# Reciprocals at the head of a group of heads, and the last core of attention put in another order

### What does this kernel compute?

```python
# first f: attention, 16 heads of 32, rotary q and k, causal
qkv = (x @ w_qkv).reshape(B, T, 3, NH, HD)
scores = jnp.einsum('bqhd,bkhd->bhqk', q, k) / math.sqrt(HD)
scores = jnp.where(causal, scores, -jnp.inf)
attn = jax.nn.softmax(scores, axis=-1)
out = jnp.einsum('bhqk,bkhd->bqhd', attn, v)
return out.reshape(B, T, D) @ w_o
# second f: attention with latent projections, then a mixture of experts
h = x + attention(rmsnorm(x, ln1_w), ...)
out = h + moe(rmsnorm(h, ln2_w), ...)   # one shared expert, the best 2 of 7 routed ones
```

### Which lines change?

The reciprocals of a group's sums move to the first 15% of the next group's steps, and the products with V 2% ahead. In the last attention core the load of the first rows (EF) moves a group ahead, the first squares (EQ 0) to the head of the third group, the second squares and rows (EQ 1, EN 1) behind the last output, and three of four steps of two output tiles ahead of the third product with V.

```diff
--- before.py
+++ after.py
@@ -140,6 +140,8 @@
         if kind in (0, 3):
             turned = [("WT", p)] if starts and kind == 3 else []
             steps = turned + y[3] + own + quarters("V", c, 3) + ([("HS", f)] if ends else [])
+            if not starts:
+                steps = [("EF",)] + steps
             if load:
                 steps[3:3] = load[4]
                 steps[7:7] = load[5]
@@ -165,7 +167,7 @@
                 return (quarters("LAT", p, 1) + quarters("LAT", p, 0) + q + keys[:4] + written + k + keys[4:])
             return quarters("LAT", p, 0) + q + keys[:4] + written + keys[4:] + k
         if not starts:
-            return [("EL",)] + [room] * AHEAD_AT[0] + [("EQ", 0)] + [room] * AHEAD_AT[1] + [("EN", 0)] + [room] * AHEAD_AT[2]
+            return [("EQ", 0)] + [room] * AHEAD_AT[0] + [("EN", 0), ("EL",)] + [room] * AHEAD_AT[1]
         if kind == 3:
             return rows_of_group(n + 4) + rows_of_group(n + 5)
         return [("WO", c)] + [("XT", p, k) for k in range(CT)] + rows_of_group(n + 4) + quarters("V", p, 0)
@@ -179,10 +181,9 @@
         steps += rows_of_group(n + 5) + rows_of_group(n + 6) + quarters("V", p, 1)
     else:
 
-        steps += [room] * AHEAD_AT[3] + [*(("XT", p, k) for k in range(CT)), ("EQ", 1)] + [room] * AHEAD_AT[4]
+        steps += [room] * AHEAD_AT[3] + [("XT", p, k) for k in range(CT)] + [room] * AHEAD_AT[4]
         for k in range(CHUNKS):
             steps += [("EW", k), room]
-        steps += [("EN", 1)]
     return steps
 
 
@@ -239,14 +240,14 @@
 
     steps = []
     if n > 0:
-        steps += [(0.0, ("O", n - 1)), *((0.05 + (0.08 if n % NG else 0.04) * t, ("I", n - 1, t)) for t in range(TT))]
+        steps += [(0.0, ("O", n - 1)), *((0.05 * t, ("I", n - 1, t)) for t in range(TT))]
     if n % NG > 0:
         steps += [(0.45, ("CL", n - 1))]
     if n + 1 < groups:
         steps += [(S_AT[0] + S_AT[1] * (3 * h + part), ("S", n + 1, h, part)) for h in range(GH) for part in range(3)]
     for j, (first, apart) in enumerate(((0.08, 0.03), (0.22, 0.04), (0.42, 0.03), (0.58, 0.03))):
         steps += [(first + apart * h, ("ST", n, j, h)) for h in range(GH)]
-    steps += [(share, ("PV", n, j)) for j, share in enumerate((0.37, 0.55, 0.74))]
+    steps += [(share, ("PV", n, j)) for j, share in enumerate((0.35, 0.53, 0.72))]
     if n + 2 < groups:
         steps += [(T_AT[n % NG], ("T", n + 2, 0)), (T_AT[n % NG] + 0.02, ("T", n + 2, 1))]
     if n + 1 < groups:
@@ -269,14 +270,18 @@
                 yield values.pop(0)
     yield from [("T", 1, 0), ("T", 1, 1), ("M", 0)]
     groups = NG * cores
+    f, last = cores - 1, groups - 1
     for n in range(groups):
-        yield from merged(head_group(n, groups), projections_between(n // NG, n % NG, cores))
-    f, n = cores - 1, groups - 1
-    yield "O", n
+        for step in merged(head_group(n, groups), projections_between(n // NG, n % NG, cores)):
+
+            if step == ("PV", last, 2):
+                yield from quarters("Y", f, 0)[:3] + quarters("Y", f, 1)[:3]
+            yield step
+    yield from [("O", last), ("EQ", 1), ("EN", 1)]
     for t in range(TT):
-        yield "I", n, t
+        yield "I", last, t
     for t in range(TT):
-        yield from quarters("Y", f, t)
+        yield from quarters("Y", f, t)[3 if t < 2 else 0:]
     yield "HS", f
 
 
@@ -570,10 +575,14 @@
                         sp.dma_start(summed[s * T:(s + 1) * T, :].rearrange("(t p) c -> p t c", p=P), rows[:, :, :])\
                           .then_inc(h_stored, 16)
 
+                def load_first():
+
+                    sp.wait_ge(h_stored, stores_of_h(max(opened(blocks)[:Ahead.OPENINGS]) + 1))
+                    sp.wait_ge(*middle.full(("XT", cores - 1, CT - 1)))
+                    sp.dma_start(normed[:, :, :], h_out[opened(blocks)[0]:opened(blocks)[0] + 1, :, :].rearrange(in_rows, p=P)).then_inc(qkv_in, 16)
+
                 def load_ahead():
 
-                    sp.wait_ge(h_stored, stores_of_h(max(opened(blocks)[:Ahead.OPENINGS]) + 1))
-                    sp.dma_start(normed[:, :, :], h_out[opened(blocks)[0]:opened(blocks)[0] + 1, :, :].rearrange(in_rows, p=P)).then_inc(qkv_in, 16)
                     for which in ("qT", "kT"):
                         sp.wait_ge(*middle.full((which, NG * cores - 1)))
                     for n, of in enumerate(shared):
@@ -586,6 +595,8 @@
                       .then_inc(turn_in, 16)
 
                 for step, *which in order:
+                    if step == "EF":
+                        load_first()
                     if step == "EL":
                         load_ahead()
                     if step == "NL":
```

### What did one profiled run look like?

One profiled execution on the slowest core, in us unless ns is written; L12 is line 12 of the kernel. 1 busy time (PEld: TensorE's weight loads), 2 busy tenths in 40 slices (PEclk: granted clock), 3 DMA queues, 4 the chain that ended last, 5 costly groups with the idle time before them and its releaser, 6 DMA issues. The chain is left out here.

```text
span 2258.9 us, 38261 instructions
## 1 busy us (share of the span) xinstructions
PE 2058.7 (91%) x12760; PEld 1471.1 (65%) x12760; DVE 1527.8 (68%) x4267; ACT 1047.8 (46%) x2154; POOL 1066.4 (47%) x1103
## 2 busy tenths in 40 slices
PE   5899989999998999999899999989689999999994
PEld 5676555767655576765557676555356778888883
DVE  5676777776666777666677776667646656565657
ACT  2345454443445444344543434454424355656554
POOL 1455654645555463555546455554525522323237
PEclk9999999999998999999899999989799999999997
DMA  5555556655545665555566555544446889999887
GB/s 174 172 138 150 151 150 178 188 135 139 160 140 150 177 189 133 140 158 143 150 168 197 149 143 153 147 113 117 136 164 243 282 233 241 214 225 234 218 238 258
DMA packets 227632, 394.74 MB, mean 175 GB/s; under 512 B 24942, under 2 KB 96238, under 8 KB 226158
## 3 DMA queue, kind: packets, MB, share of 16 engines
q1 hardware_dynamic: 164638, 294.69, 45.0%
q0 software_dynamic: 16064, 36.84, 8.8%
q10 hardware_dynamic: 46736, 60.77, 8.0%
HBM read 144.68 MB, written 146.35 MB: 129 GB/s over the span
## 5 line engine op out<-in xcount | busy, mean ns | idle before, releaser
L1044 DVE CUSTOM_DVE_ANT_0 unused<-score,mask 128x128 bf16<-128x128 f32 (+3 forms) x1024 | 468.3, 487 | 263.3 <-PE score L1280 245.6
L792 ACT ACTIVATE probs<-scoresT 128x512 f32<-128x512 f32 (+3 forms) x1024 | 426.5, 437 | 468.5 <-PE scoresT L1303 453.5
L1303 PE MATMUL scoresT<-stacks 97*128 97x256 f32 (+2 forms) x1024 | 399.0, 404 | 37.4 <-ACT probs L792 26.2
L697 POOL TENSOR_TENSOR probs<-probs 128x1536 f32<-128x1536 f32 (+1 forms) x128 | 375.1, 2931 | 34.1 <-PE out_ps L1317 24.8
L1280 PE MATMUL score<-stacks 96*128 96x256 f32 (+2 forms) x1024 | 347.9, 385 | 20.8 <-DVE rowmax L1044 17.8
L1162 PE MATMUL middle<-weights_by_part,xh 128*128 128x256 f32 x1792 | 343.9, 287 | 6.4 <-DVE weights_by_part L1013 4.6
L686 POOL TENSOR_SCALAR_AFFINE_SELECT probs<-probs 128x512 f32<-128x512 f32 x256 | 164.8, 644 | 345.1 <-ACT probs L792 345.1
L2510 PE MATMUL into<-xh,weights_by_part 128*128 128x512 f32 (+1 forms) x960 | 301.6, 382 | 4.5 <-PEq L468 2.4
L1162 PEld LDWEIGHTS middle<-weights_by_part,xh 128*128 128x128 f32 x1792 | 291.1, 192 | 17.6 <-DVE weights_by_part L1013 5.3
L1303 PEld LDWEIGHTS scoresT<-stacks 97*128 97x128 f32 x1024 | 195.5, 194 | 161.7 <-ACT probs L792 92.7
L1280 PEld LDWEIGHTS score<-stacks 96*128 96x128 f32 x1024 | 183.7, 195 | 152.8 <-issue 116.6
(11 more groups left out here) (233 smaller groups left out, 3242.5 us busy)
## 6 DMA issues: line engine op xcount, KB each, us to landing
stacks<-rows SPq DMA_DIRECT2D x768, 128.0 KB, 2.4
x_slots<-mask ACTq DMA_DIRECT2D x57, 1032.0 KB, 5.3
rows<-in_L_attn_x SPq DMA_DIRECT2D x16, 1024.0 KB, 5.8
weights_by_part<-parts_kept SPq DMA_DIRECT2D x7, 2048.0 KB, 8.8
raw<-in_gates SPq DMA_DIRECT2D x24, 512.0 KB, 6.7
raw<-in_ups SPq DMA_DIRECT2D x24, 512.0 KB, 5.9
raw<-in_downs SPq DMA_DIRECT2D x24, 512.0 KB, 6.8
rows<-x_slots SPq DMA_DIRECT2D x11, 1032.0 KB, 7.1
```

The source lines that it names most:

```text
L697: pool.tensor_tensor(probs[0][:, :, P * j:T], probs[0][:, :, P * j:T], probs[j][:, :, :], ALU.add)\
L792: act.activation(probs[j][:, h, 0:width], scoresT[:, u % ST_BANKS, first:first + width], ACT.Exp, scale=SCALE).then_inc(exp_done, 1)
L1044: ins = dve.tensor_tensor_reduce(unused[t][:, :], score.bank(name)[:, first:first + width], mask[:, T - width:T], 1.0, MASKED, ALU.add, AL ...
L1303: pe.matmul(scoresT[:, u % ST_BANKS, 0:T - first], heads[0:ROWMAX + 1, 1, h, j * P:(j + 1) * P], heads[0:ROWMAX + 1, 0, h, first:T], start ...
```

### What were the times without the change?

| | whole span, 2258.9 us | 1200 to 1590 us | 1590 to 1616 us | 1616 to 1640 us | 1640 to 1657 us |
|---|---|---|---|---|---|
| TensorE busy, us | 2058.7 | 366.28 | 17.27 | 14.67 | 14.64 |
| VectorE busy, us | 1527.8 | 270.90 | 16.60 | 13.88 | 7.41 |
| ScalarE busy, us | 1047.8 | 176.71 | 10.81 | 14.76 | 0.00 |
| GpSimd busy, us | 1066.4 | 203.92 | 11.25 | 12.86 | 0.39 |
| TensorE clock granted | 0.963 | 0.97 | 0.74 | 0.66 | 0.98 |

### What was predicted before the run?

The prediction took TensorE to bound the kernel, with large gaps left in attention only in its last two groups. Its terms, 5 + 4.5 + 3 = 12.5 us, gave 2245 us, 8 in 10 between 2236 and 2254.

### What happened to the run time?

Run time went down by 1.2%.

The kernel after the change takes 2231.75 us (median of 4 runs, 2229.24 to 2234.36) against 2257.43 us before (4 runs beside it, 2252.98 to 2262.41): ratio 0.9882, 95% interval 0.9865 to 0.9899. That is 25.7 us by the medians, twice the 12.5 us that the prediction's terms add up to.

The account below looks back on a forecast made before the run.

Parts of the forecast that it names:

- 5 us in the second last group: Second last group: first squares moved to where VectorE waits for scores shorten the 4.04 us wait and free the maxima's transfer; 5 us.
- 4.5 us in the last group with the closing output: Last group: earlier mask, six output steps filling the gap left, and a closing output about 1.5 us shorter; 4.5 us.
- 3 us over all others: 62 other groups: reciprocals leave the stretch of maxima, so scores wait less; 3 us, less what earlier products lose at masks.
- a loss at the masks: 62 other groups: earlier products with V lose some of the 3 us gain at masks; no size of its own given.
- the 17.8 us that the prediction started from: All waits of scores for maxima before the change, part of them in the second last group; 3 us of gain counted.
- The feared hold-up of the projections' banks: Heads of 62 groups: four reciprocals in a row delay rotations; 0.3 us each, 18.6 us in all, about 2267 us; slower 0.05.
- 9.5 us were forecast: The gain at the end of attention: 5 us in the second last group and 4.5 us in the last.
- 4.04 us of wait: Second last group: TensorE waits because four squares on VectorE delay the last maxima; to shrink to about 0.5 us.
- The other wait there, 1.86 us: Second last group: TensorE waits for the negated maxima's transfer after ScalarE scales rows for 2.56 us; scaling would no longer delay it.
- the masks came earlier as forecast: Last group: power on GpSimd moved behind the last output lets the mask, waited for 4.95 us, come up to 4 us earlier.
- the six output steps: Last group: six of the 16 output steps, 5.4 us of the 14.40, fill the gap left by the mask.
- The closing output was to become 1.5 us shorter: Closing output: only about 1.5 us shorter, as each remaining step needs a reciprocal and a free one of two banks.

### Why was the prediction wrong: the clock was left out, and one term had the wrong sign?

The forecast was 2245 us, 12.5 us of gain: 5 us in the second last group, 4.5 us in the last group with the closing output, and 3 us over all others. Measured were 2231.75 us against 2257.43, ratio 0.9882 (0.9865 to 0.9899), below the lowest of the range that was given. The direction was right; the place of the gain was not.

**The main cause is TensorE's clock, not its waits.** The prediction's sum has waits in it and no term for the clock. In the first 61 of 64 groups of attention the kernel gained 18.6 of the 26.3 us by which the traces of before and after differ. TensorE was busy 1392.6 us there in place of 1407.4 for the same work, 14.8 us less, while its idle time shrank by 3.8 us, which is about as much as it differed between two traces whose kernels don't differ in this stretch (the kernel before, 106.8, and the one with the last attention core alone changed, 103.6). Of the busy time 76.3 us passed at half clock before and 47.4 us after; at full clock that work takes about half the time, and the difference is worth 14.4 of the 14.8 us.

The spread of the runs agrees. The 25 runs of the kernel before on one chip spread from 2256 to 2271 us while the mean clock goes from 0.966 to 0.955, 12.7 us for 0.01 by a straight line through them (correlation -0.91); 25 on another chip give 16.8 us (-0.93). The mean clock after the change is 0.973 (4 runs), against 0.963 in the traced run of before and 0.960 over the 25. By these lines 0.010 to 0.013 of clock is 13 to 22 us of the 25.7. This is worked out, not set by an experiment.

The Trainium skill, page "TensorE: Matmul & The Clock Gate", section "What's actually happening", says that half clock is the default which activity lifts, and that the point at which this happens after a kernel's start varies from run to run. These runs agree that it varies, and not only at the start: the mean clock over the whole span runs from 0.955 to 0.966 over runs of one program.

**The products with V, moved 2% ahead.** The prediction counted them as a loss at the masks, to be taken off the 3 us. Alone, they were worth 13 us (ratio 0.9941, 0.9923 to 0.996), half of all. The loss was there: TensorE's waits for GpSimd's masks grew from 7.2 to 12.8 us. What the prediction didn't look for is what else changes places with a product when a share moves. In the second groups of attention cores 2, 6, 10 and 14 the first product went ahead of transposes that had waited 1.37 us for rows from ScalarE. Moved in these four groups alone, the products made the kernel 10 us faster (0.9955, 0.9933 to 0.9977); in the trace these groups became 12.3 us shorter, 3.4 us of it idle time and 8.8 us busy time, as the clock was at half for 23.9 us of them in place of 47.8. Moved in all others, they made it 9 us faster (0.996, 0.9935 to 0.9984) without less idle time: the mean clock rose to 0.967. At the ends of the last groups of cores 1, 5, 9 and 13 the clock was at half at 18 of 20 places with the products where they were, and at 3 of 12 with them moved, with the same waits in front.

**The reciprocals at the head.** The size was off: with this part alone the kernel was 10 us faster (0.9956, 0.9939 to 0.9973), not 3. Scores waited 7.1 us for maxima in place of 11.3, which is the mechanism that was forecast, and near the size. (Of the 17.8 us that the prediction started from, 5.4 are one wait at the very start, and only 0.6 are in the second last group.) The clock rose by 0.002, 2.7 us by the line of that chip. About 3 us of the 10 are not accounted for. The feared hold-up of the projections' banks by four reciprocals in a row didn't show: with this part alone TensorE was idle for 102.4 us of the first 61 groups, against 106.8.

**The last two groups.** 9.5 us were forecast; that part alone gave 4.5 us (ratio 0.998, 0.9963 to 0.9996), and 6.1 us by its trace. In the second last group 4.04 us of wait became 0.88, as read, and that is what was gained there with that part alone (3.2 us); in the whole change it was 1.3 us, as the mean clock of that group was 0.66, against 0.76 before. The other wait there, 1.86 us for the transfer of the maxima, was laid to ScalarE's scaling alone. With that part alone ScalarE was free and TensorE still waited 1.68 us: the transfer was issued sooner, while loads filled the DMA engines, and took 3.9 us in place of 1.9. It fell to 0.19 us only in the whole change.

In the last group the masks came earlier as forecast: the waits of 4.95 and 2.71 us for them are gone, and the six output steps took the place with 5.39 us. The closing output was to become 1.5 us shorter and became 1.7 us longer: from the end of the sums to the end of the output it took 16.1 us, against 14.3 with all 16 steps in it. The prediction had put the second squares out of the way of the mask and left out what they stand in front of now. They start at 1612.37 us, behind a split of weights on VectorE, and the first reciprocal begins at 1614.82, though its sums are done at 1613.2; TensorE waits 3.02 us for it and 0.91 us for a free bank. From the transpose of the last group's maxima to the experts' first product the whole change gained 5.1 us, 4.5 forecast: near by luck, as the part ahead of the closing output became 6.9 us shorter, more than forecast, and made up for that loss.

**What stays open.** Why the order of the products changes how long the clock stays at half, and whether it falls, is not settled. In the four groups with the wait of 1.37 us the half clock begins ahead of that wait in every trace that has it, by 1.0 to 5.4 us, so that wait doesn't bring it on; with the product moved, it ends sooner. The simplest idea, that less waiting is enough, was tried: a product that nobody reads, 1.05 us long in that wait, left the time (0.9988, 0.9967 to 1.0009) and the half clock (44.4 us in the four groups, 47.8 before) about as they were. The same in the wait of 2.03 us, ahead of the sums, has not been measured. That a mere shift in time, whatever moves, deals the falls anew is not excluded: the sums behind that wait went at either clock in traces of the same code.

### What carries over to other kernels?

Before summing waits, read the granted clock by stage and compare busy time for the same instructions: a TensorE that is 91% busy can be busy at half clock, and more can be won there than in its waits. When a share in an ordered list moves, list every pair of steps that changes places, on each engine, and above all what a ready step overtakes that was waiting; such a swap in 4 of 64 groups was worth 10 us by itself. Work moved to "behind the last step" is still ahead of what comes next on its engine: look at what its queue holds at that time. A transfer that is issued sooner can run into loads that were over before: look at what the DMA engines carry then.

### What did the hardware show that was not expected?

The clock fell at waits as short as 0.89 and 0.57 us close together, and not at each: behind the same 2.03 us of wait 16 sums took 1.26 us in one place and 2.36 us in another of the same execution. A transfer of 8 KB took 1.9, 2.4 and 3.9 us from issue to landing in three traces, the longest while other loads filled the DMA engines. Between runs of one program on one chip the mean clock ranged from 0.955 to 0.966, and the time with it by 15 us, so that a single pair of traces can't price an edit of some us in this kernel.
